# An attention kernel: one search matmul per key tile, and the shift row through DRAM

### What is the reference?

```python
def conv1x1(x, w):
    return jnp.einsum('bchw,oc->bohw', x, w * (1.0 / np.sqrt(w.shape[1])))

def casual_attention(q, k, v):
    score = jax.nn.softmax(jnp.einsum('bcn,bcm->bnm', q, k), axis=-1)
    return jnp.einsum('bnm,bcm->bnc', score, v)

th, ph, g = (conv1x1(feature_map, w).reshape(B, L, HW) for w in (w_theta, w_phi, w_g))   # L = 64, HW = 4096
lat = casual_attention(th, ph, g).reshape(B, L, H, W)
sa_out = gamma_sa * conv1x1(lat, w_o) + feature_map
enc = conv1x1(sa_out, w_theta).reshape(B, L, HW)
lat2 = casual_attention(enc, concepts, concepts).reshape(B, L, H, W)   # over 256 concepts
out = gamma_moca * conv1x1(lat2, w_o) + sa_out
```

### What does the change do?

`SEARCHED` is replaced by a plan. In the first block of a batch, 32 searches for block 1 are spread over tiles 0 to 21, and tiles 22 to 31 do the first 10 searches of the block after it. In the later blocks tiles 0 to 21 do searches 10 to 31 of the next block, one each, and tiles 22 to 31 the first 10 of the one after; the last but one block has none in those ten tiles. The queries of the block after the next are loaded at the start of a block. The maxima are negated on VectorE, stored to DRAM (128 partitions of 4 numbers) and loaded back as a row of 512 numbers into partition 64 of `queries_shift`; the first block of a batch keeps `shift_row`.

```diff
-SHIFT_STEP = 27
-SEARCHED = [min(SEARCHES, -(-(t + 1) * SEARCHES // 26)) for t in range(KEYTILES)]
+EARLY = 10
+
+def search_plan(first, late):
+    plan = [[] for _ in range(KEYTILES)]
+    due = KEYTILES - EARLY
+    for t in range(due):
+        lo, hi = (t * SEARCHES // due, (t + 1) * SEARCHES // due) if first else (t + EARLY, t + EARLY + 1)
+        plan[t] = [(1, i) for i in range(lo, hi)]
+    if not late:
+        for t in range(due, KEYTILES):
+            plan[t] = [(2, t - due)]
+    return plan
...
+    shift_dram = nc.dram_tensor("shift_scratch", (2, BLOCK), fp32).ap()
+    shift_store = shift_dram.rearrange("a (p s) -> a p s", s=SUBS)
+    shift_load = shift_dram.rearrange("a (p s) -> a s p", s=SUBS)
...
+            def load_shift_row(b, j):
+                done = counted(b * (BLOCKS - 1) + j)
+                sp.wait_ge(top_ready, done)
+                sp.dma_start(shift_store[j % 2, :, :], raw(neg_max[:, :])).then_inc(shift_stored, 16)
+                sp.wait_ge(shift_stored, counted(16 * done))
+                row = raw(queries_shift[64:65, j % 2, :]).rearrange("a (s p) -> a s p", s=SUBS)
+                sp.dma_start(row, shift_load[j % 2:j % 2 + 1, :, :], allow_slow_non_contiguous=True)\
+                  .then_inc(row_loaded[j % 2], 16)
...
             def attend(b, j, side):
+                if j < BLOCKS - 2:
+                    load_next(b, j)
                 if j < BLOCKS - 1:
                     sp.wait_ge(scores_ready, counted((b * BLOCKS + j) * KEYTILES))
                     load_shift_q(b, j + 1)
...
                 if j < BLOCKS - 1:
                     load_side(b, j + 1, side)
-                if j < BLOCKS - 2:
-                    load_next(b, j)
+                if j < BLOCKS - 1:
+                    load_shift_row(b, j + 1)
...
                     exp_scores(b, j, t)
-                    if t == SHIFT_STEP + LEAD - 1 and not last:
-                        copy_shift(b, j + 1, 1 - parity)
...
+            def negate_max(b, j):
+                done = b * (BLOCKS - 1) + j
+                dve.wait_ge(row_max_ready, b * BLOCKS + j + 1)
+                if not (isinstance(done, int) and done == 1):
+                    dve.wait_ge(shift_stored, 16 * (done - 1))
+                nc.vector.tensor_scalar(neg_max[:, :], raw(row_max[:, :]), -1.0, None, ALU.mult).then_inc(top_ready, 1)
...
                     if not last:
-                        for i in range(done, SEARCHED[t]):
-                            take_max((n + 1) * SEARCHES + i, tile_max[:, i % SUBS, i // SUBS:i // SUBS + 1],
+                        for ahead, i in plan[t]:
+                            if ahead == 2 and i == 0:
+                                dve.wait_ge(row_max_ready, n + 2)
+                            take_max((n + ahead) * SEARCHES + i, tile_max[:, i % SUBS, i // SUBS:i // SUBS + 1],
                                      max_bank[i % 2])
-                        if done < SEARCHES == SEARCHED[t]:
-                            finish_max(n + 1)
-                        done = SEARCHED[t]
+                            if i == SEARCHES - 1:
+                                finish_max(n + 1)
+                    if not last and t == KEYTILES - EARLY:
+                        negate_max(b, j + 1)
...
-                    if not last:
-                        if t == 0:
-                            pe.wait_ge(search_q_loaded[1 - parity], 16 * (b * (BLOCKS // 2) + (j + 1) // 2 + 1))
-                        if done < SEARCHED[t]:
-                            search(kb + 1, 1 - parity, done)
-                        if t == SHIFT_STEP:
-                            shift_row(kb + 1)
+                    if not last and plan[t]:
+                        planned(*plan[t][0])
                     ahead = t + LEAD
                     if ahead < KEYTILES or not last:
                         if ahead == KEYTILES:
                             pe.wait_ge(shift_loaded[1 - parity], 16 * (b * (BLOCKS // 2) + (j + 1) // 2 + 1))
-                            pe.wait_ge(shift_taken, kb + 2)
+                            pe.wait_ge(row_loaded[1 - parity],
+                                       16 * (b * (BLOCKS // 2 - parity) + (j + 2 - parity) // 2))
...
                     if not last:
-                        for i in range(done + 1, SEARCHED[t]):
-                            search(kb + 1, 1 - parity, i)
-                        done = SEARCHED[t]
+                        for ahead, i in plan[t][1:]:
+                            planned(ahead, i)
```

More of the change, by code:

```diff
@@ L111, in attention_kernel @@
         row_max = sb("row_max", [PART, SUBS], fp32r)
+        neg_max = sb("neg_max", [PART, SUBS], fp32r)
         probs = sb("probs", [PART, NE, BLOCK])
@@ L167, in attention_kernel @@
         shift_loaded = [sem(f"shift_loaded{i}") for i in range(2)]
+        top_ready, shift_stored = sem("top_ready"), sem("shift_stored")
+        row_loaded = [sem(f"row_loaded{i}") for i in range(2)]
         sums_copied, sums_turned = sem("sums_copied"), sem("sums_turned")
@@ L233, in batch @@
                 attend(b, 0, 0, side, first=True)
-                with loop(0, (BLOCKS - 2) // 2) as pair:
+                with loop(0, (BLOCKS - 4) // 2) as pair:
                     attend(b, 2 * pair + 1, 1, side)
                     attend(b, 2 * pair + 2, 0, side)
+                with loop((BLOCKS - 4) // 2, (BLOCKS - 2) // 2) as pair:
+                    attend(b, 2 * pair + 1, 1, side)
+                    attend(b, 2 * pair + 2, 0, side, late=True)
                 attend(b, BLOCKS - 1, 1, side, last=True)
@@ L483, in mix_low_step, with attend @@
                                         raw(lane.mix_split[64:128, :]), ALU.subtract).then_inc(mix_low, 1)
-            def attend(b, j, parity, side, first=False, last=False):
+            def attend(b, j, parity, side, first=False, last=False, late=False):
                 n = b * BLOCKS + j
@@ L559, in copy_shift @@
             def copy_shift(b, j, parity):
-                act.wait_ge(shift_ready, b * BLOCKS + j + 1)
+                act.wait_ge(shift_ready, b + 1)
                 nc.scalar.activation(queries_shift[64:65, parity, :], max_bank[0][0:1, :], ACT.Copy)\
@@ L807, in attend @@
                     finish_max(n)
-                done = 0
+                plan = search_plan(first, late)
                 for t in range(KEYTILES):
                     if not last:
-                        for i in range(done, SEARCHED[t]):
-                            take_max((n + 1) * SEARCHES + i, tile_max[:, i % SUBS, i // SUBS:i // SUBS + 1],
+                        for ahead, i in plan[t]:
+                            if ahead == 2 and i == 0:
+                                dve.wait_ge(row_max_ready, n + 2)
+                            take_max((n + ahead) * SEARCHES + i, tile_max[:, i % SUBS, i // SUBS:i // SUBS + 1],
                                      max_bank[i % 2])
-                        if done < SEARCHES == SEARCHED[t]:
-                            finish_max(n + 1)
-                        done = SEARCHED[t]
+                            if i == SEARCHES - 1:
+                                finish_max(n + 1)
+                    if not last and t == KEYTILES - EARLY:
+                        negate_max(b, j + 1)
                     add_share(b, j, t - ADD_LAG)
@@ L1022, in attend @@
                     pe.wait_ge(shift_loaded[0], 16 * (b * (BLOCKS // 2) + 1))
-                    pe.wait_ge(shift_taken, kb + 1)
+                    pe.wait_ge(shift_taken, b + 1)
                     pe.wait_ge(values_ready, (b + 1) * BLOCKS + FIRST)
@@ L1028, in attend, with planned @@
                         score(b, 0, t, 0)
-                done = 0
+                plan = search_plan(first, late)
+                def planned(ahead, i):
+                    searched = 1 - parity if ahead == 1 else parity
+                    if i == 0:
+                        pe.wait_ge(search_q_loaded[searched], 16 * (b * (BLOCKS // 2) + (j + ahead) // 2 + 1))
+                    search(kb + ahead, searched, i)
                 for t in range(KEYTILES):
                     n = kb * KEYTILES + t
-                    if not last:
-                        if t == 0:
-                            pe.wait_ge(search_q_loaded[1 - parity], 16 * (b * (BLOCKS // 2) + (j + 1) // 2 + 1))
-                        if done < SEARCHED[t]:
-                            search(kb + 1, 1 - parity, done)
-                        if t == SHIFT_STEP:
-                            shift_row(kb + 1)
+                    if not last and plan[t]:
+                        planned(*plan[t][0])
                     ahead = t + LEAD
```

### What did one profiled run look like?

How to read it: one execution, slowest core, us unless ns; L and a number is a source line. 1 busy time by engine, 2 the same in 40 slices (tenths; PEclk the granted TensorE clock), 3 DMA queues, 4 the chain that set the end, 5 groups by cost and what they waited for, 6 DMA issues and landing times.

```text
span 3720.8 us, 60161 instructions
## 1 busy us (share of the span) xinstructions
PE 3496.1 (94%) x15304; PEld 2079.9 (56%) x15304; DVE 2235.9 (60%) x3567; ACT 1815.4 (49%) x3073; POOL 2285.8 (61%) x1732
## 2 busy tenths in 40 slices
PE   6999999999999989999899999999999999999974
PEld 5555565556555565555655556555565556555542
DVE  6666366654666556664666646666466665666543
ACT  4444454445545555454554445454455545544531
POOL 2666556664666737777466665776556665666732
PEclk9999999999999999999999999999999999999986
DMA  4000120002222242222422223222232224122278
GB/s 136 11 13 8 45 69 21 20 16 91 83 71 74 69 134 64 70 70 69 128 77 76 76 73 104 77 76 73 93 106 75 76 63 121 50 77 71 66 233 266
DMA packets 215667, 296.93 MB, mean 80 GB/s; under 512 B 79537, under 2 KB 80049, under 8 KB 215473
## 3 DMA queue, kind: packets, MB, share of 16 engines
q1 hardware_dynamic: 215472, 294.70, 26.6%
HBM read 185.60 MB, written 83.89 MB: 72 GB/s over the span
## 4 chain that ended last, share of the span: by engine, by line
PE 79%; DVE 9%; issue 6%; ACT 2%; DMA 2%; POOL 1%; DVEq 0%; ACTq 0%; SPq 0%; POOLq 0%
PE sum_bank L1061 25%; PE max_bank L874 12%; PE score_bank L939 11%; PE score_bank L941 10%; DVE tile_max L712 6%; PE score_bank L904 4%; PE side_bank L904 3%; PE side_bank L992 3%; ACT probs L576 1%; PE side_bank L1007 1%; PE side_bank L952 1%; PE side_bank L892 1%; PE side_bank L954 1%; PE side_bank L1009 1%; DVE cqueries L778 1%
## 5 line engine op out<-in xcount | busy, mean ns | idle before, releaser
L463 POOL TENSOR_TENSOR pool_total<-pool_total,probs 128x512 f32<-128x512 f32 x1408 | 1808.1, 1284 | 737.9 <-ACT probs L576 660.6
L712 DVE TENSOR_REDUCE tile_max<-max_bank 128x1 f32<-128x512 f32 (+1 forms) x1920 | 1295.7, 689 | 869.9 <-PE max_bank L874 837.2
L576 ACT ACTIVATE probs<-score_bank 128x512 f32<-128x512 f32 x2048 | 1203.6, 599 | 1074.1 <-PE score_bank L941 1038.9
L1061 PE MATMUL sum_bank<-probs,values 128*64 128x512 f32 x4096 | 935.4, 598 | 0.0
L939 PE MATMUL score_bank<-queries,keys_high 128*128 (+1 forms) x2048 | 859.8, 420 | 43.7 <-ACT probs L576 30.8
L874 PE MATMUL max_bank<-keys_high,search_q 128*128 128x512 f32 x1792 | 815.7, 456 | 17.2 <-DVE tile_max L712 1.6
L941 PE MATMUL score_bank<-queries_shift,keys_low 128*128 128x512 f32 x2048 | 815.6, 398 | 0.0
L1061 PEld LDWEIGHTS sum_bank<-probs,values 128*64 128x64 f32 x4096 | 271.2, 136 | 531.4 <-issue 473.0
L874 PEld LDWEIGHTS max_bank<-keys_high,search_q 128*128 128x128 f32 x1792 | 338.9, 189 | 359.2 <-DVE tile_max L712 160.0
L939 PEld LDWEIGHTS score_bank<-queries,keys_high 128*128 128x128 f32 x2048 | 390.6, 191 | 225.2 <-ACT probs L576 114.1
L941 PEld LDWEIGHTS score_bank<-queries_shift,keys_low 128*128 128x128 f32 x2048 | 390.3, 191 | 71.7 <-issue 3.3
(11 more groups left out here) (158 smaller groups left out, 3206.6 us busy)
## 6 DMA issues: line engine op xcount, KB each, us to landing
x_in<-in_x SPq DMA_DIRECT2D x64, 1024.0 KB, 5.7
resid<-in_x SPq DMA_DIRECT2D x56, 1024.0 KB, 5.5
out<-resid SPq DMA_DIRECT2D x56, 1024.0 KB, 4.4
search_q<-queries SPq DMA_DIRECT2D x64, 256.0 KB, 3.0
lat_in<-lat_scratch SPq DMA_DIRECT2D x120, 128.0 KB, 3.1
mix_in<-lat_scratch SPq DMA_DIRECT2D x112, 128.0 KB, 3.2
mix_in<-clat_scratch SPq DMA_DIRECT2D x112, 128.0 KB, 3.3
queries_shift<-queries SPq DMA_DIRECT2D x64, 128.0 KB, 4.4
```

Source lines behind the costliest of these rows:

```text
L463: nc.gpsimd.tensor_tensor(pool_total[:, :], pool_total[:, :], probs[:, t % NE, :], ALU.add)\
L576: nc.scalar.activation(probs[:, t % NE, :], score_bank[t % 2][:, :], ACT.Exp).then_inc(probs_ready, 1)
L712: nc.vector.reduce_max(out, searched[:, :], AX.X).then_inc(max_taken, 1)
L1061: mm(sum_bank[half, :], values[:, u, :], probs[:, u % NE, :], start=u < 2, stop=u >= KEYTILES - 2).then_inc(probs_used, 1)
```

### How fast was the old version?

| | before |
|---|---|
| time, median of 3 runs | 3721.21 us (3718.08 to 3722.58) |
| profiled execution: its own time, its span | 3722.62 us, 3720.8 us |
| mean granted TensorE clock | 0.975 |
| TensorE matmul (PE) busy | 3496.1 us, 94% of the span |
| VectorE (DVE) busy | 2235.9 us, 60% |
| GpSimd (POOL) busy | 2285.8 us, 61% |
| ScalarE (ACT) busy | 1815.4 us, 49% |
| DMA, mean busy share of 16 engines (queue 1) | 26.6% |
| chain that ended last | PE 79%, DVE 9%, issue 6%, ACT 2%, DMA 2% |

### What did the forecast say?

TensorE was taken to bound the kernel, its loss lying inside an almost gapless stream. Pair waits and turning matmuls, 72 us over 56 blocks, less 12 us given back, made about 60 us net: 3661 us, range 3615 to 3750.

### What happened to the run time?

The kernel needs nearly the same time, 0.28% less.

| | before | after |
|---|---|---|
| time, median of 11 runs | 3722.74 us | 3713.29 us |
| ratio to before, 95% interval | | 0.9972 (0.9964 to 0.9979) |
| profiled execution: its own time, its span | 3722.62 us, 3720.8 us | 3711.43 us, 3709.6 us |
| mean granted TensorE clock | 0.975 | 0.975 |
| PE busy | 3496.1 us | 3467.6 us |

The change made the kernel faster by 0.28%, 9 us, where 60 us were forecast. These are lines of the page of the kernel after: busy time, the kinds of packets, the chain of waits, and the costliest groups.

A forecast was written before the change was run, and what follows sets the result against it.

The forecast's parts named there:

- the pairs cost about 1.05 us in a block: TensorE, steady blocks: an extra search meeting the next tile's first waits for VectorE's reduction; three visible pairs lose about 1.05 us.
- this loss is won in 56 blocks: With one search per tile, pair waits and turning matmuls go from 56 of 64 blocks: 56 x (1.05 + 0.24) = 72 us.
- the 12 us: Estimated give-back: first blocks pack 32 searches into 22 tiles; in the last six tiles VectorE reduces beside residual adds.
- 6 x 1.29 = 7.7 us: Forecast gain per block on TensorE, 1.05 us of pair waits plus 0.24 us of turning matmuls, taken over six blocks.
- the row's four matmuls give 0.24 us in a block: The four TensorE matmuls that turn the shift row take 0.24 us, saved in 56 of 64 blocks.
- the two transfers of the row add nothing: Store and load in series after the maxima take 4 to 6 us, arriving a few us before the score needing them.
- The rival: Row load takes 11 us; 56 blocks each wait about 3 us on TensorE, time about 3830 us; chance of slower 0.21.

### Why was the prediction wrong?

The direction was right and the size was wrong: 60 us were forecast, 9 us were measured (ratio 0.9972). The main cause is that the change moved the load of the search reductions on VectorE and lessened what TensorE waits for it only a little. With each reduction halved, the kernel before took 70 us less and the kernel after still 60 us less, and both then took the same time, 3653.2 and 3653.4 us. The change ended the waits inside the pairs (two searches back to back in one key tile, the second waiting for a reduction). It put reductions where VectorE had less room for them: into tiles 24 to 31 of a block, beside the residual adds of the output (VectorE busy 78% of that stretch before, 93% after), and into the first block of each batch.

- **That the pairs cost about 1.05 us in a block** was right in its sum, in part by luck. With the reductions halved in the kernel before, and no search moved, a block with output work lost 1.13 us. The second searches of the three pairs account for 0.74 us of it; about 0.4 us was lost at single searches and at scores, most of it in tiles 8 to 15, which the prediction did not name.
- **That this loss is won in 56 blocks** was the step that failed: it took a wait that goes away for time won, and put nothing on the waits that come in its place in the ordinary blocks beyond a share of the 12 us. In 25 blocks with output work, the four stretches between the sum matmuls (eight key tiles each) changed by -0.44, -0.69, -0.50 and +1.53 us, in sum -0.10 us. About 0.4 us of the last is new waits in tiles 24 to 31, where an output matmul started 0.85 us after a score, behind a residual add that stood in VectorE's queue behind an addition and two reductions. With the reductions halved after the change, these tiles fell from 8.71 to 8.22 us; with the exponential halved they stayed at 8.72. In tiles 0 to 23 about 0.5 us less was won than six searches fewer and the pair waits would give. Scores there wait for the exponential: halving it after the change gave 0.72 us in a block, of which the runs don't show how much was there before. Only in the first two batches, where tiles 24 to 31 had no residual adds, was the gain in the blocks behind the first one larger than forecast: 19.6 and 12.3 us, of which 2.3 us each are moved searches, against 6 x 1.29 = 7.7 us.
- **That 12 us are given back** in the first blocks and beside the residual adds was mis-sized. The first blocks grew by about 35 us. Of that, 18.4 us are ten searches each that the last block but one saves; about 17 us are waits, and the waits beside the residual adds in the other blocks come on top. In the first blocks, tiles 8 to 15 rose from 8.37 to 10.86 us, with searches that wait 0.6 and 1.4 us for VectorE. With the reductions shortened to a quarter in the first blocks alone, the kernel took 3683.75 us, 29.5 us less.
- **That the row's four matmuls give 0.24 us in a block** was not borne out where output work stands beside them. With the row left out of the kernel before, tiles 24 to 31 fell by 0.09 us in those blocks; an output matmul waited instead. That kernel took longer, 3737.7 us, with pauses of ScalarE that lengthened one batch by 9.6 us, and so its time doesn't price the row.
- **That the two transfers of the row add nothing** was right: TensorE waited 0.4 us for it in the whole span. No landing is recorded for the load, which the prediction put at 4 to 6 us; in the fourth block of the fifth batch its packets were over about 3 us after its issue. The rival, a load that comes too late, did not happen.
- **Missing from the sum** was the second copy of the blocks' code: the change runs the last pair of blocks ahead of the final one in a loop of its own, so that the last but one can leave out ten searches. After the change four batches began late, 11.5 us in all. ScalarE's first copy came late there, and TensorE then stood for 1.2 to 3.2 us after that copy and its own work were done, with nothing shown that released either engine. Instruction packets grew from 117 to 171 on queue 14 and from 78 to 107 on queue 8. Splitting the loop in the kernel before, on ScalarE, VectorE and GpSimd and not on TensorE, cost 6 us (ratio 1.0014); queue 14 then moved 171 packets and queue 8 still 78, ScalarE's pauses stood elsewhere, and TensorE lost nothing at the start of a batch. That the code is the cause of the four late starts is therefore likely, not shown.

By the traces' spans: 51.9 us won in the later blocks, about 35 lost in the first ones, 11.5 lost to the late starts, and about 6 won in the projections and at the two ends, which no run explains.

### What carries over to other kernels?

A wait seen on a saturated engine is worth its length only if the engine that causes it has room where the work is moved to. So before spreading work evenly, add up the other engine's instructions in each stretch, in its queue order: here the reductions, residual adds and additions of tiles 24 to 31 filled 93% of VectorE's time, where they had filled 78%. And when a plan starts earlier, look at the first turn of the loop, which has to do the ordinary work and the head start.

### What did the runs show of the hardware?

- A row of 512 single numbers, loaded from DRAM into one partition in 56 blocks, held TensorE up only once as far as the profile lists waits, for 0.4 us; the store of 128 x 16 bytes ahead of it landed in 1.4 us.
- A split loop with unchanged work made the kernel slower by 0.14%, with five pauses of ScalarE of 2.2 to 2.5 us that nothing shown released. In each of the five a packet of instructions on queue 14 began 1.9 to 2.1 us before ScalarE went on. The Trainium skill, in "Runtime: NRT & Kernel Launch", section "Instruction fetch mechanics", says that a taken branch to a target outside the window of instructions held forces a transfer before execution goes on; the pauses of this case and the packets inside them agree with that, but they are near each other in time alone, and no run here shows that one caused the other.
- After both waits of TensorE in the timeline above, the next matmul came 0.34 us after the one that had waited, where 0.23 is the free pace (2010.71 to 2011.05, and 2016.93 to 2017.27), so each cost about 0.11 us beyond its own length.
